# Mixture-of-experts rows in pages that stay open across chunks, with results added to the output in device memory

**Profile.** The page is one execution under the profiler, slowest core; times in us unless marked ns, Lnnn a source line. Parts: engine busy times, 40 slices in busy tenths (PEclk is TensorE's granted clock), DMA queues, the critical chain, the costliest instruction groups (busy, mean ns, idle before and its releaser), DMA issues. The chain is left out here.

```text
span 1886.1 us, 33798 instructions
## 1 busy us (share of the span) xinstructions
PE 1685.9 (89%) x11755; PEld 1544.8 (82%) x11755; DVE 1171.8 (62%) x2599; ACT 1100.0 (58%) x1935; POOL 626.5 (33%) x625
## 2 busy tenths in 40 slices
PE   5999988988999999999999999999899997578871
PEld 4778777877999998998988899988899987578861
DVE  2656556644666756667766676785566775366563
ACT  2576556545776666776666666666576764244430
POOL 0100110461000545021376222246512247474165
PEclk8999999989999999999999999999999998798995
DMA  6264522343444646545666555565645467698895
GB/s 209 79 212 157 179 96 90 137 146 127 163 132 146 208 174 230 171 143 169 234 241 227 169 165 165 190 208 190 231 149 174 138 235 276 232 300 299 304 358 176
DMA packets 189961, 359.70 MB, mean 191 GB/s; under 512 B 20528, under 2 KB 98272, under 8 KB 189664
## 3 DMA queue, kind: packets, MB, share of 16 engines
q1 hardware_dynamic: 164976, 290.37, 45.7%
q0 software_dynamic: 24576, 67.14, 10.2%
q10 hardware_dynamic: 240, 0.03, 0.0%
HBM read 344.88 MB, written 154.14 MB: 265 GB/s over the span
## 5 line engine op out<-in xcount | busy, mean ns | idle before, releaser
L652 POOL DMA_INDIRECT xs<-late,slot x256 | 263.3, 1029 | 174.1 <-DMA late<-xn2d 99.3
L1278 PE MATMUL O<-W_hi,act_hi 128*128 128x256 f32 x1024 | 302.3, 295 | 20.9 <-DVE act_lo L1116 20.9
L684 POOL TENSOR_TENSOR rrms<-ms,neg_half 128x4 f32<-128x4 f32 x32 | 36.4, 1139 | 833.0 <-DVE ms L1075 833.0
L666 POOL DMA_INDIRECT late<-ys,slot x256 | 255.5, 998 | 167.6 <-issue 89.2
L1279 PE MATMUL O<-W_lo,act_hi 128*128 128x256 f32 x1024 | 286.8, 280 | 0.0
L1280 PE MATMUL O<-W_hi,act_lo 128*128 128x256 f32 x1024 | 286.7, 280 | 0.0
L850 ACT ACTIVATE gelu<-F,b_of 128x256 f32<-128x256 f32 x340 | 142.6, 470 | 214.8 <-PE F L1280 197.1
L1116 DVE TENSOR_TENSOR act_lo<-y,act_hi 128x512 fp32r<-128x512 f32 x256 | 176.4, 689 | 147.1 <-ACT act_hi L753 147.0
L1278 PE MATMUL F<-bT_hi,w_in 128*128 128x256 f32 x680 | 215.9, 317 | 26.8 <-DMA w_in<-w1d 25.6
L747 ACT ACTIVATE y<-y,cols 128x512 f32<-128x512 f32 x256 | 183.2, 716 | 91.4 <-DVE y L1111 91.4
L1278 PE MATMUL A<-agg_hi,W_hi 128*128 128x512 f32 x512 | 210.3, 411 | 11.8 <-DVE y L1111 11.6
(11 more groups left out here) (168 smaller groups left out, 3985.1 us busy)
## 6 DMA issues: line engine op xcount, KB each, us to landing
w_in<-w1d SPq DMA_DIRECT2D x170, 512.0 KB
w_in<-w2d SPq DMA_DIRECT2D x170, 512.0 KB
xb<-xs SPq DMA_DIRECT2D x170, 256.0 KB
ys<-late SPq DMA_DIRECT2D x170, 256.0 KB
b_in<-b2d SPq DMA_DIRECT2D x170, 128.0 KB
x_in<-in_x_dram SPq DMA_DIRECT2D x32, 512.0 KB, 7.6
xn2d<-xn SPq DMA_DIRECT2D x32, 512.0 KB, 4.2
x2d<-x SPq DMA_DIRECT2D x32, 512.0 KB, 3.0
```

The source lines that it names most:

```text
L652: pool.indirect_dma_start(xs_dram[c % 2], bass.IndirectOffsetOnAxis(ap=slot[:, c % 3, t, k:k + 1], axis=0), xst[:, g % 3, b, :], None).the ...
L666: pool.indirect_dma_start(yg[:, u % 4, k, :], None, ys_dram[c % 2], bass.IndirectOffsetOnAxis(ap=slot[:, c % 3, (g - g0) * GB + b, k:k + 1 ...
L684: pool.tensor_tensor(rrms[:, :], ms[:, 1, :], neg_half[:, :], ALU.pow).then_inc(S["powr"], 1)
L1278: pe.matmul(dst, hi, m_hi, start=start, stop=False, skip_group_check=True)
```

**Old kernel.**

| what | value |
|---|---|
| time, median of 3 (lowest to highest) | 1876.15 us (1871.89 to 1876.43) |
| the profiled execution | 1887.86 us, span 1886.1 us |
| TensorE busy | 1685.9 us, 89% of the span |
| VectorE, ScalarE, GpSimd busy | 1171.8, 1100.0, 626.5 us |
| one indirect transfer on GpSimd: scatter, gather (256 of each) | 1.03, 1.00 us busy |
| mean granted TensorE clock | 0.953 |
| data moved by the DMA engines | 359.70 MB |
| loads of w1, of w2 and of rows, stores of results | 170 issues of each |

**Computes.**

```python
# graph layer: x + GNN(layernorm(x))
agg = eps * x + einsum('bnm,bmd->bnd', adjacency, x)          # x: layernorm of the input
h   = silu(rmsnorm(agg @ W1 + b1))                            # 256 -> 1024
x   = x_in + h @ W2 + b2                                      # 1024 -> 256
# experts: x + MoE(layernorm(x)), 16384 tokens
rw, re = top_k(softmax(tokens @ router_w.T), 2); rw = rw / rw.sum(-1)
for e in range(8):
    y   = gelu(tokens @ w1[e] + b1[e]) @ w2[e] + b2[e]        # 256 -> 256 -> 256
    out = out + combine[:, e:e + 1] * y
```

**Modification.** Chunks are now 4, 4, 4, 4, 4, 4, 4, 2 and 2 groups. An expert's rows go on filling its open page (256 rows) from one chunk to the next, and only pages that are full are computed, as numbered blocks: 9 after the first chunk, 16 after each of the next six, 8, then 15, and 8 last blocks for what is left in each expert's open page: 136. Seven of the blocks and the places that stay empty are guarded by a zero weight or an index out of range.
Each scattered row carries four more columns (token number, first expert, and two numbers from which its weight is formed), so a block knows where its rows belong. A block's result is weighted on ScalarE and added to the output in device memory by two indirect transfers with an add; the graph layer's output is stored to the output directly. The stores of results, the gathers, the loads of the graph layer's output, the zeroing of the row buffers and the combination on VectorE are gone. From iteration 32 on all remaining blocks run in one iteration, and the last chunk is routed and scattered between them.

The diff, cut to its core (the arithmetic that finds each row's place grows from 31 small VectorE operations a chunk to 64, with 23 more in the last; its lines are left out):

```diff
-CHUNK_GROUPS = (6, 6, 6, 6, 6, 2)
+CHUNK_GROUPS = (4, 4, 4, 4, 4, 4, 4, 2, 2)
 BS = 256
-SCATTER_GROUPS = 3
-TAIL_BLOCKS = 8
-GATHER_LAG = 6
-RES_AHEAD = 4
+SCATTER_GROUPS = 2
+KEEP = 4
 FREE = 2
+RING = 8
+EXTRA = 4
...
         for ng in CHUNK_GROUPS:
-
-            nb = ng * GB * P * 2 // BS + NE - 1
-            self.chunks.append((g, ng, n, nb))
-            g, n = g + ng, n + nb
+            g += ng
+            sure.append(2 * g * GB * P // BS - (NE - 1 if g < NG else 0))
...
-            if it > NG:
-                k = min(left, TAIL_BLOCKS)
+            if it >= NG - 1:
+                k = left if it == NG else min(left, KEEP)
...
         @block.sync
-            def store_block(n):
...
-                sp.dma_start(block_rows(ys_dram, n), yb[:, n % 2, :, :]).then_inc(S[f"ys{n % 2}"], 16)
+            def after_taken(n):
...
-                    sp.dma_start(x2_dram[q], x2[:, :, :].rearrange("p b d -> p (b d)")).then_inc(S["res_out"], 16)
...
+                    sp.dma_start(out[q * GB:(q + 1) * GB, :, :].rearrange("b n d -> n b d"), x2[:, :, :]).then_inc(S["res_out"], 16)
...
         @block.gpsimd
-            def gather(g):
...
+            def add_block(n):
+                c = plan.chunk_of[n]
+                if n == plan.chunks[c][2]:
+                    pool.wait_ge(S["res_out"], 16 * (plan.chunks[c][0] + plan.chunks[c][1]))
+                pool.wait_ge(S["yw"], BT * (n + 1))
+                if n >= 1:
+                    pool.wait_ge(S["added"], 16 * BT * n)
+                for t in range(BT):
+                    pool.indirect_dma_start(out_rows, bass.IndirectOffsetOnAxis(ap=target[:, n % RING, t:t + 1], axis=0),
+                                            yb[:, n % RING, t, :], None, compute_op=ALU.add).then_inc(S["added"], 16)
...
             def body(it):
...
-                for g in plan.at(plan.combine, it):
-                    gather(g)
                 halves = scatter_halves(it)
+                if it <= NG:
+                    for m in plan.at(plan.run, q):
+                        add_block(m)
...
+                if it >= NG:
+                    after_groups(it)
+
+            def after_groups(it):
+                blocks = plan.at(plan.run, it)
+                for k, m in enumerate(blocks):
+                    if k >= 1:
+                        add_block(m - 1)
+                    if SLOTS_AT <= k < SLOTS_AT + 2 * plan.chunks[LAST][1]:
+                        h = k - SLOTS_AT
+                        scatter(plan.chunks[LAST][0] + h // 2, ((0, 1), (2, 3))[h % 2])
+                    elif 0 <= k - SLOTS_AT - 2 * plan.chunks[LAST][1] < NE:
+                        fill_empty(k - SLOTS_AT - 2 * plan.chunks[LAST][1])
+                add_block(plan.blocks - 1)
...
         @block.scalar
+            def weigh(n):
+                act.wait_ge(S["yb"], n + 1)
+                for t in range(BT):
+                    act.activation(yb[:, n % RING, t, :], yb[:, n % RING, t, :], ACT.Copy,
+                                   scale=row_weight[:, n % RING, t:t + 1]).then_inc(S["yw"], 1)
...
+                    for o in plan.outs_after(m):
+                        weigh(o)
...
         @block.vector
+            def row_targets(m):
...
+                if m >= RING:
+                    dve.wait_ge(S["added"], 16 * BT * (m - RING + 1))
+                dve.tensor_scalar(target[:, r, :], xb[:, m % 2, :, D], -1.0, None, ALU.add).then_inc(S["target"], 1)
...
+                dve.tensor_tensor(row_weight[:, r, :], row_weight[:, r, :], xb[:, m % 2, :, D + 2], ALU.add).then_inc(S["weight"], 1)
...
-            def combine(u):
...
```

More of the change, by code:

```diff
@@ L34, in __init__ @@
         self.chunks = []
-        g = n = 0
+        sure = [0]
+        g = 0
         for ng in CHUNK_GROUPS:
-            nb = ng * GB * P * 2 // BS + NE - 1
-            self.chunks.append((g, ng, n, nb))
-            g, n = g + ng, n + nb
+            g += ng
+            sure.append(2 * g * GB * P // BS - (NE - 1 if g < NG else 0))
         assert g == NG
-        self.blocks = n
-        self.nb_max = max(c[3] for c in self.chunks)
+        self.full = sure[-1]
+        g = 0
+        for c, ng in enumerate(CHUNK_GROUPS):
+            self.chunks.append((g, ng, sure[c], sure[c + 1] - sure[c]))
+            g += ng
+        self.last = len(self.chunks) - 1
+        self.chunks.append((NG, 0, self.full, NE))
+        self.blocks = n = self.full + NE
+        self.entries = []
+        for c, (g0, ng, n0, nb) in enumerate(self.chunks[:-1]):
+            self.entries.append((max(n0, 0), min(2 * (g0 + ng) * GB * P // BS, self.full)))
+        self.nb_max = max(max(c[3] for c in self.chunks), max(b - a for a, b in self.entries), self.chunks[-2][3] + NE)
         self.nt_max = max(c[1] for c in self.chunks) * GB
@@ L50, in __init__ @@
         for c, (g0, ng, _, _) in enumerate(self.chunks):
+            if ng == 0:
+                self.avail.append(self.avail[-1])
+                continue
             last = g0 + ng - 1
             self.route[last + 1] = c
+            if c == self.last:
+                self.avail.append(NG)
+                continue
             it = max(last + 2, free)
@@ L78, in __init__ @@
             n, it = n + k, it + 1
[L81 to L128, removed]
+        self.iterations = NG + 1
+        assert self.it_of[-1] == NG
     def row_of(self, n):
@@ L227, in gnn_moe_kernel @@
     NBLK, NTM, NBM = plan.blocks, plan.nt_max, plan.nb_max
[L228 to L233, removed]
+    DX = D + EXTRA
+    LAST = plan.last
+    TOKENS = NG * GB * P
+    HALF_OPEN = (BS - 1) / 2 / BS
+    ROUND = 12582912.0
+    OUTSIDE = 1048576.0
+    xs_dram = nc.dram_tensor("xs", [NBLK, P, BT * DX], F32, kind="Internal").ap()
+    xs_rows = xs_dram.rearrange("a p (t d) -> (a p t) d", t=BT)
+    out_rows = out.rearrange("b n d -> (b n) d")
     xn2_dram = nc.dram_tensor("xn2d", [NG, P, GB * D], F32, kind="Internal").ap()
@@ L255, in gnn_moe_kernel @@
         rev = sb("rev", [P, NE])
-        chunk_tiles = sorted({c[1] * GB for c in plan.chunks})
+        chunk_tiles = sorted({c[1] * GB for c in plan.chunks[:-1]})
         first_tile = {nt: sb(f"first_tile{nt}", [P, NE, nt]) for nt in chunk_tiles}
-        first_expert = sb("first_expert", [P, NE])
-        slots_no = sb("slots_no", [P, NBM])
+        first_expert = sb("first_expert", [P, 2, NE])
+        expert_no = sb("expert_no", [P, NE])
+        page_no = sb("page_no", [P, plan.full])
+        token_no = sb("token_no", [P, NG * GB])
         ROWS = 2 * NJ + 2 * KC * NE
@@ L306, in gnn_moe_kernel @@
         b1_of = sb("b1_of", [P, KC, NBLK])
[L308 to L312, removed]
+        late = sb("late", [P, 8192])
+        xst = late[:, 0:3 * GB * DX].rearrange("p (s b d) -> p s b d", s=3, b=GB)
+        yb = late[:, 8192 - RING * BT * D:8192].rearrange("p (s t d) -> p s t d", s=RING, t=BT)
         W1_stage = late[:, 0:2048].rearrange("p (k h) -> p k h", k=KC)
@@ L394, in scattered, with weights_done, may_lack @@
             return [16 * 2 * GB * len([g for g in range(last) if g % 3 == s]) for s in range(3)]
[L396 to L400, removed]
+        def weights_done(n):
+            return 3 * (n + 1) + len([m for m in range(n + 1) if may_lack(m)])
+        def may_lack(m):
+            k = plan.row_of(m)
+            return plan.full - (NE - 1) <= k < plan.full
         def burst(it):
@@ L426, in chunk_rows @@
             def chunk_rows(n):
-                for s, v in enumerate(scattered(plan.chunk_of[n])):
+                for s, v in enumerate(scattered(min(plan.chunk_of[n], LAST))):
                     sp.wait_ge(S[f"sc{s}"], v)
+                if plan.chunk_of[n] > LAST:
+                    sp.wait_ge(S["empty"], 16 * 2 * NE)
             def load_rows(n):
+                know(n)
                 if n >= 2:
                     sp.wait_ge(S["bT"], n - 1)
-                sp.dma_start(xb[:, n % 2, :, :], block_rows(xs_dram, n)).then_inc(S[f"rows{n % 2}"], 16)
+                    sp.wait_ge(S["weight"], weights_done(n - 2))
+                sp.dma_start(xb[:, n % 2, :, :].rearrange("p t d -> p (t d)").unsqueeze(1),
+                             xs_dram[bass.ds(known[n][2], 1), :, :].rearrange("a p f -> p a f")).then_inc(S[f"rows{n % 2}"], 16)
             known = {}
@@ L563, in _ @@
                     sp.wait_ge(S["res"], GB * (q + 1))
-                    sp.dma_start(x2_dram[q], x2[:, :, :].rearrange("p b d -> p (b d)")).then_inc(S["res_out"], 16)
-                for g in plan.at(plan.res_first, it):
-                    load_res(g)
+                    sp.dma_start(out[q * GB:(q + 1) * GB, :, :].rearrange("b n d -> n b d"), x2[:, :, :]).then_inc(S["res_out"], 16)
                 for n in plan.rows_first(it):
@@ L590, in _ @@
                     after_turn(n)
-                for n in plan.at(plan.run, it):
+                for k, n in enumerate(plan.at(plan.run, it)):
+                    if it == NG and k == 2:
```

(137 more changed lines are left out.)

339 lines of the change are left out of this document (222 added, 117 removed), and 2 rows, old and new, of the table S.

**Estimate beforehand.** TensorE was to set the pace while groups come, then weight loads and GpSimd's one-at-a-time adds: 1541.8 - 80 + 20 + 254 + 10, about 1745 us of span, 10 us less without the profiler: 1735 us, range 1650 to 1820.

**Effect.** The kernel now needs 4.9% more time.

The changed kernel takes 1967.47 us (median of 4, 1965.68 to 1976.37) against 1876.29 us before: slower by 4.9%, ratio 1.0491 with a 95% interval of 1.0452 to 1.0531. Its profiled execution took 1976.37 us with a span of 1974.6 us, 88.5 us more than the span before.

A forecast was written before the change was run, and what follows sets the result against it.

The forecast's parts named there:

- 5.4 us for a block of the tail: After the last burst that follows a group: 47 blocks left for 58, at 5.4 us each, 254 us in all.
- a landing between 2.6 and 5.8 us: GpSimd's adds, one block after the one before has landed: with two issues of 1.03 us, some 5 to 7 us a block.
- The scatters that stand among the adds: In the tail: the last chunk's scatters and the fills come between the blocks' adds; no separate time was given.
- 5.2 us for each of the last 58 blocks of the kernel before: Tail of the kernel before: 58 blocks from 1541.8 us until about 1840 us, well above TensorE's pace.
- Ten us for the last add: End of the kernel: 10 us for the last add to land, in place of 45 us of gathering and combining.
- 80 us less while groups come: Before the last burst that follows a group: 23 blocks fewer at 3.3 to 4 us, about 80 us less.
- 20 us given back: While groups come: three early three-block iterations and twice the small VectorE work of placing rows, nine chunks for six, cost 20 us.
- The way to a slower kernel: Adds in device memory at about 10 us a block: 40 us of every iteration, tail 470 us, about 2050 us; slower: chance 0.08.

**Why the prediction was wrong.**

The forecast was 1735 us, faster by 7.5%; measured were 1967.5 us. In spans the sum had been 1745 us against 1974.6 us, 229 us too little: 52 us up to the last burst that follows a group (1482 against 1534.1 us), and 176 us behind it (264 against 440.5 us).

**The step that failed: 5.4 us for a block of the tail.** The mechanism was named, GpSimd adds one block only when the block before has landed, but it was mis-sized, and the term that failed most is the landing. The forecast took two issues of 1.03 us and a landing between 2.6 and 5.8 us, which are what scatters and gathers needed in the kernel before; that adds up to 4.7 to 7.9 us, was given as "some 5 to 7" and taken as 5.4, which leaves 3.3 us for the landing. In the changed kernel a block takes 9.6 us (11 blocks from 1808.9 to 1914.1 us): 1.85 us from the first add to the second, 7.0 us in the mean from the second add's start to its landing (4.0 to 9.9 us by the chain that ended last), and 0.75 us until the next add. With nothing else moving, at the end, the landing takes 3.7 us and a block 6.4 us, still more than 5.4. A chain that has no slack runs at the sum of its links, and none of its links had been measured under the load of the tail. The scatters that stand among the adds were named and given no price of their own: the first add of the last 47 blocks went out 27 us behind the start of the burst, behind 16 scatters of 1.3 us each. (The forecast also read 5.2 us for each of the last 58 blocks of the kernel before, where the rows give 5.1; nothing hangs on it.)

**The main cause of the measured outcome is this wait.** Each block's adds wait for the landing of the block before, and through VectorE and the load queue TensorE waits with them. With each result buffer adding to fixed rows of its own, so that adds may overlap, the kernel took 1972.0 us with the wait and 1801.5 us without it: 170.6 us for one wait, and the difference between 5.0% slower and 4.1% faster than the kernel before. Without any add it took 1747.1 us, so the adds' issue and traffic are worth another 54 us. With most loads of weights left out and the wait kept it took 1889.0 us, the wait falling to 3 us and a block to 6.5 us in the last 120 us: the loads stretch the landings, the wait turns every stretched landing into lost time. That the wait can't simply be left out is a matter of the results: a token's two experts add to the same row. The Trainium skill's page "DMA: Bandwidth & Descriptors", section "Rules for kernel authors", says that an accumulating transfer reads its destination and writes it later with nothing holding the bytes in between, and that the earlier transfer's semaphore has to be waited for; no run here let two adds meet on one row.

**Ten us for the last add.** The adds ran 8 blocks behind at the end, the length of the ring of results, and 52 us passed between the last Gelu and the end of the span. The forecast had put 10 us there, as if one add were left. A ring between a fast and a slow stage ends full.

**80 us less while groups come, 20 us given back.** 23 blocks less came to 80 us, and that price is right: an iteration without anything special takes 44.9 us with four blocks, 48.4 us with five before. But the given-back part was mis-sized: the last burst that follows a group came 7.7 us earlier than before and not 60, so some 72 us were given back. Most of it shows from iteration 11 to 30, where the changed kernel needs 1004.6 us for 80 blocks and the kernel before 1027.1 us for 105, 22.5 us less in place of 87. If all of them were plain it would be 20 times 44.9, or 898 us: 107 us go to the iterations that begin, route or place a chunk and to smaller losses, against about 42 us in the kernel before (1027.1 less 20 times 48.4 and five blocks at 3.5). With the adds left out of the changed kernel it is still 97 us, so the adds are 10 us of this. The trace shows what placing does, in the timeline of VectorE of the changed kernel (start us, us, instruction),

```profile
1052.46 0.41 DVE L1115 TENSOR_TENSOR among<-page_no,first_no 128x184 f32<-128x184 f32 x1
...
1058.38 0.29 DVE L1177 TENSOR_REDUCE b_of<-ended 128x16 f32<-128x128 f32 x1
1058.59 0.74 DVE L1281 SCALAR_TENSOR_TENSOR y<-A,cols,rb 128x512 f32<-128x512 f32 x1
```

and in that of TensorE:

```profile
1053.55 0.40 PE L1451 MATMUL A<-agg_hi,W_lo 128*128 128x512 f32 x1
...
1059.38 0.50 PE L1449 MATMUL A<-agg_hi,W_hi 128*128 128x512 f32 x1 [3.57 <-DVE y L1281]
...
1061.37 0.63 PE L1449 MATMUL A<-agg_hi,W_hi 128*128 128x512 f32 x1
```

For 6.1 us VectorE works through small operations of 0.1 to 0.4 us, many of which need the one before, and the next group's first result (L1281) waits behind them. TensorE idles 3.57 us, and then its matmuls take 0.63 us each in place of 0.40 for about 3 us, with a granted clock of 0.50 from 1060.3 to 1063.7 us. An average busy share of VectorE of 67% says nothing of such a string at the wrong place. Fewer chunks alone were no cure: with seven for nine, without adds, the last group's iteration began at 1502.9 us in place of 1492.2 us. As that run also put eight blocks into each of the last three iterations before it, it doesn't show what a chunk costs; how the excess is made up beyond the placing stays open.

**The way to a slower kernel had been named**, an add of 10 us a block and a tail of 470 us, with 2050 us in all and a chance of 0.08. Its tail came (467.6 us behind the start of the last group's iteration), its other half did not: while groups come, eight adds an iteration, two for each of four blocks, fit beside TensorE, and the whole was 1967 us. With the price of one link unknown by a factor of two, that chance was far too small, and the range had no room for it.

**What to carry to other kernels.**

A chain of "issue, land, then issue the next" needs to be priced as the sum of its links under the traffic of its own stage, not by landings of transfers that overlapped: here 9.6 us a block under load and 6.4 us alone, where 5.4 us had been assumed from landings of 2.6 and 5.8 us. Where one engine's ring of results is drained by such a chain, ask what the first consumer of a free slot holds up: here it was VectorE, then the load of the next rows, then TensorE, whose own list of waits named weights and never the adds. Removing a fifth of the blocks could not pay while a new wait stood in the stage in which nothing else was left to do.

**What the runs showed of the hardware that wasn't expected.**

The issue of an indirect transfer with an add holds GpSimd 1.58 us, that without an add 1.02 us, in the same kernel. A pair of such adds (128 rows of 1 KB each) landed 3.7 us behind the start of its second issue when nothing else moved, and 4.0 to 9.9 us behind it beside loads of weights. GpSimd's queue took 20.1% of the 16 DMA engines' time for 71.10 MB of adds and scatters in the changed kernel, against 10.2% for 67.14 MB of scatters and gathers before.

The granted clock fell where TensorE waited in every block: 0.73 in the stage behind the groups of the changed kernel, 0.91 with adds to fixed rows and no wait between them, 0.95 without adds. Of the two levels, 1.2 and 2.4 GHz, it was then often at the lower; the block's first matmuls took 0.40 us there in the median, 0.28 us at best. What the lower clock costs by itself isn't shown: with each result buffer adding to fixed rows it was 0.78 in this stage with the wait and 0.91 without it.
